# A new order of the side work in a software-pipelined layer-norm, attention and expert-FFN kernel

## The edit

Every piece of misc work keeps its instructions; the slots in which the engines do them change.

| work | slot before | slot after |
|---|---|---|
| V projection and its copies (row b+1) | 3 | 13 |
| row maxima, half 1 (row b), VectorE | 3 | 0 |
| transpose and split of these maxima | 4 | 3 |
| first FFN product, 4 parts | 5, 6, 7, 8 | 4, 5, 6, 7 |
| second FFN product, 4 parts | 9, 10, 10, 11 | 8, 9, 10, 11 |
| first PV part of a half 0 | 5 | 4 |
| second split of Q and first of K, ScalarE | 4, 4 | 4, 5 |
| third split of Q, second rest of K, third split of K, GpSimd | 5, 5, 7 | 5, 6, 8 |
| second split of K, ScalarE | 6 | 7 |
| split of W1, ScalarE and GpSimd | 10, 11 | 8, 9 |
| residual sum, GpSimd | 4 | 10 |
| reciprocals, VectorE | 9 | 7 |
| normalisation, VectorE | 15 | 13 |

On SyncE the gather goes ahead of the loads of the maxima, and the spreading of the reciprocals goes between the two halves of the stack loads.

```diff
@@ -100,11 +100,11 @@
 
 
     PV_PARTS = [[0], [1, 7], [2, 6], [3, 5], [4]]
-    PV_SLOT = {5: (0, 0, 0), 6: (0, 0, 1), 8: (0, 0, 2), 10: (0, 0, 3), 12: (0, 0, 4),
+    PV_SLOT = {4: (0, 0, 0), 6: (0, 0, 1), 8: (0, 0, 2), 10: (0, 0, 3), 12: (0, 0, 4),
                14: (0, 1, 0), 15: (0, 1, 1), 17: (0, 1, 2), 1: (-1, 1, 3), 3: (-1, 1, 4)}
 
-    FFN_SLOTS = [5, 6, 7, 8]
-    FFN2_SLOTS = {9: [0], 10: [1, 2], 11: [3]}
+    FFN_SLOTS = [4, 5, 6, 7]
+    FFN2_SLOTS = [8, 9, 10, 11]
     LOADS = 16 * 2 * 2 * len(RUNS)
     M_LOADS = 16 * 2 * 3
 
@@ -318,7 +318,7 @@
                     sp.dma_start(parts_view((q_parts_dram, k_parts_dram)[qk], half),
                                  parts[64 * half:64 * half + 64, qk, :, :]).then_inc(parts_written[half], 16)
 
-            def load_stack(b, off, half, par, last_use):
+            def load_stack(b, off, half, par, last_use, groups=(0, 1)):
 
 
                 free, written = value(sp, last_use), value(sp, at(32, b, off, 31))
@@ -326,7 +326,7 @@
                     sp.wait_ge(scores_done, free)
                 sp.wait_ge(parts_written[half], written)
                 cols = slice(half * HALF_COLS, (half + 1) * HALF_COLS)
-                for g in range(2):
+                for g in groups:
                     q, k = (dram[half, 0:3 * DH, g * HALF_COLS:(g + 1) * HALF_COLS].rearrange("(c d) n -> d c n", c=3)
                             for dram in (q_parts_dram, k_parts_dram))
                     for q_part, row, n in RUNS:
@@ -401,19 +401,21 @@
                 if has(-1):
                     sp.wait_ge(pv_copied, at(2, b, -1, 1))
                     write_pv(1)
+                if has(-1):
+                    gather(b, -1)
                 if has(0):
                     load_m_rows(b, 0, 1, par)
-                if has(-1):
-                    gather(b, -1)
                 if has(2):
                     for qk in range(2):
                         write_parts(b, qk)
                 if has(-1):
                     write_recips(b)
                 if has(2):
-                    load_stack(b, 2, 0, par, at(SLOTS, b, 0, 8))
+                    load_stack(b, 2, 0, par, at(SLOTS, b, 0, 8), groups=(0,))
                 if has(-1):
                     spread_recips(b)
+                if has(2):
+                    load_stack(b, 2, 0, par, at(SLOTS, b, 0, 8), groups=(1,))
                 if has(1):
                     load_m_rows(b, 1, 0, 1 - par)
                 if has(0):
@@ -499,27 +501,25 @@
                         rest(b, 0)
                         if b != -2:
                             rotate(b, 1)
-                    if k == 4 and has(-1):
-
-                        added, loaded = value(pool, at(1, b, -1, 0)), value(pool, at(16, b, -1, 15))
-                        pool.wait_ge(const_loaded, CONSTS)
-                        pool.wait_ge(ffn_done, added)
-                        pool.wait_ge(res_loaded, loaded)
+                    if k == 5 and has(2):
+                        last_part(b, 0)
+                    if k == 6 and has(2) and b != -2:
+                        rest(b, 1)
+                    if k == 6 and has(3):
+                        pool.wait_ge(var_done, at(1, b, 3, 0))
+                        pool.tensor_tensor(rstd[:, :], var_eps[:, :], minus_half[:, :], ALU.pow)\
+                            .then_inc(rstd_done, 1)
+                    if k == 8 and has(2) and b != -2:
+                        last_part(b, 1)
+                    if k == 10 and has(-1):
+
+                        pool.wait_ge(ffn_done, at(1, b, -1, 0))
+                        pool.wait_ge(res_loaded, at(16, b, -1, 15))
                         if later(v := at(1, b, -2, 0)):
                             pool.wait_ge(out_done, v)
                         pool.tensor_tensor(resid[:, :, :], ffn[1 - par][:, :, :], x_res[:, :, :], ALU.add)\
                             .then_inc(residual_done, 1)
-                    if k == 5 and has(2):
-                        last_part(b, 0)
-                        if b != -2:
-                            rest(b, 1)
-                    if k == 6 and has(3):
-                        pool.wait_ge(var_done, at(1, b, 3, 0))
-                        pool.tensor_tensor(rstd[:, :], var_eps[:, :], minus_half[:, :], ALU.pow)\
-                            .then_inc(rstd_done, 1)
-                    if k == 7 and has(2) and b != -2:
-                        last_part(b, 1)
-                    if k == 11 and has(2):
+                    if k == 9 and has(2):
                         pool.wait_ge(w1_hi_done, at(1, b, 2, 0))
                         pool.tensor_tensor(w1_lo[:, :], w1_sb[:, :], w1_hi[:, :], ALU.subtract)\
                             .then_inc(w1_lo_done, 1)
@@ -582,7 +582,7 @@
                         part(b, 0, 0)
                     if k == 3 and has(-1):
                         copy_pv(b, -1, 1)
-                    if k == 3 and has(1):
+                    if k == 13 and has(1):
                         if b == -1:
                             act.wait_ge(pad_ready, 8)
                         act.wait_ge(v_ps_done, at(1, b, 1, 0))
@@ -593,12 +593,13 @@
                                 ACT.Copy).then_inc(v_done, 1)
                     if k == 4 and has(2):
                         part(b, 0, 1)
+                    if k == 5 and has(2):
                         part(b, 1, 0)
                     if k in FFN_SLOTS and has(1):
                         relu(b, par, FFN_SLOTS.index(k))
-                    if k == 6 and has(2):
+                    if k == 7 and has(2):
                         part(b, 1, 1)
-                    if k == 10 and has(2):
+                    if k == 8 and has(2):
 
                         act.wait_ge(expert_loaded, at(64, b, 2, 63))
                         nc.scalar.activation(w1_hi[:, :], w1_sb[:, :], ACT.Copy).then_inc(w1_hi_done, 1)
@@ -736,12 +737,8 @@
                 for off, i in projections(b, k):
                     if has(off):
                         project(b, off, par if off == 2 else 1 - par, i, has)
-                if k == 3 and has(1):
-                    if has(2):
-                        pe.wait_ge(rope_done, at(4, b, 2, 3))
-                    elif later(v := at(1, b, -2, 0)):
-                        pe.wait_ge(out_done, v)
-
+                if k == 13 and has(1):
+                    pe.wait_ge(m_split, at(8, b, 1, 1))
                     for j in range(NBLK):
                         for r in range(2):
                             last = nc.tensor.matmul(
@@ -750,9 +747,9 @@
                                 wqkv_sb[:, 2 * D:3 * D].rearrange("k (h r c) -> k h r c", r=2, c=2 * DH)[:, :, r, :],
                                 start=True, stop=True)
                     last.then_inc(v_ps_done, 1)
-                if k == 4 and has(0):
-                    if has(1):
-                        pe.wait_ge(v_done, at(2, b, 1, 1))
+                if k == 3 and has(0):
+                    if has(2):
+                        pe.wait_ge(rope_done, at(4, b, 2, 3))
                     else:
                         pe.wait_ge(out_done, at(1, b, -2, 0))
                     transpose_max(b, 0, 1)
@@ -762,21 +759,21 @@
                         if has(0):
                             pe.wait_ge(m_split, at(8, b, 0, 5))
                         else:
-                            pe.wait_ge(v_done, at(2, b, 1, 1))
+                            pe.wait_ge(rope_done, at(4, b, 2, 3))
                         pe.wait_ge(w1_lo_done, at(1, b, 1, 0))
                     else:
                         pe.wait_ge(relu_done, at(FC, b, 1, c - 1))
                     split_product(misc_ps[:, :], w1_hi[:, 128 * c:128 * c + 128], w1_lo[:, 128 * c:128 * c + 128],
                                   1 - par).then_inc(ffn1_done, 1)
                 if k in FFN2_SLOTS and has(1):
-                    if k == 9:
+                    t = FFN2_SLOTS.index(k)
+                    if t == 0:
                         pe.wait_ge(relu_done, at(FC, b, 1, FC - 1))
-                    for t in FFN2_SLOTS[k]:
-                        for c in range(FC):
-                            last = nc.tensor.matmul(misc_ps[:, 128 * t:128 * t + 128],
-                                                    hT[:, c, 128 * t:128 * t + 128], w2_sb[1 - par][:, c, :],
-                                                    start=(c == 0), stop=(c == FC - 1))
-                    if k == 11:
+                    for c in range(FC):
+                        last = nc.tensor.matmul(misc_ps[:, 128 * t:128 * t + 128],
+                                                hT[:, c, 128 * t:128 * t + 128], w2_sb[1 - par][:, c, :],
+                                                start=(c == 0), stop=(c == FC - 1))
+                    if t == TT - 1:
                         last.then_inc(ffn2_done, 1)
                 if k == 12 and has(1):
                     pe.wait_ge(ffn_done, at(1, b, 1, 0))
@@ -785,7 +782,7 @@
```

(12 more changed lines are left out.)

## What the kernel has to compute

```python
xn = layernorm(x)                               # no scale or shift, eps 1e-5
q, k, v = split(xn @ w_qkv)                     # 16 heads of width 8
q, k = apply_rope(q), apply_rope(k)
scores = einsum('bhqd,bhkd->bhqk', q, k) * 8 ** -0.5
attn = softmax(where(causal, scores, finfo.min), axis=-1)
attn_out = einsum('bhqk,bhkd->bhqd', attn, v) @ w_out
e = argmax(mean(xn, axis=1) @ Wr + br)          # one of 8 experts for a whole row
ffn_out = relu(xn @ W1[e] + b1[e]) @ W2[e] + b2[e]
out = x + attn_out + ffn_out
```

## The kernel as it stood

| what | before |
|---|---|
| median of 3 executions | 708.05 us (705.93 to 712.05) |
| the profiled execution | 708.33 us, span 706.6 us |
| PE busy | 592.0 us (84%) |
| DVE busy | 557.6 us (79%) |
| ACT busy | 419.5 us (59%) |
| POOL busy | 401.3 us (57%) |
| 16 DMA engines, main queue | 38.7% |

### Its profile

How to read it: one execution, slowest core, us unless ns; L and a number is a source line. 1 busy time by engine, 2 the same in 40 slices (tenths; PEclk the granted TensorE clock), 3 DMA queues, 4 the chain that set the end, 5 groups by cost and what they waited for, 6 DMA issues and landing times. The chain is left out here.

```text
span 706.6 us, 23338 instructions
## 1 busy us (share of the span) xinstructions
PE 592.0 (84%) x9056; PEld 330.8 (47%) x9056; DVE 557.6 (79%) x1089; ACT 419.5 (59%) x546; POOL 401.3 (57%) x682
## 2 busy tenths in 40 slices
PE   1277898989898998989998998989999998989861
PEld 1144454545445454544545454544545454545421
DVE  4569888888897888879888888889898887685711
ACT  1222666656575666647576666667576665666760
POOL 5432647567574656647574756657484755643460
PEclk9669899999999999999999999999999999999995
DMA  2443424353533345353344535353443535241221
GB/s 73 119 113 91 107 83 140 107 159 98 150 115 115 107 124 156 96 146 104 114 116 124 149 112 154 105 155 105 120 129 112 141 115 151 83 127 59 67 80 63
DMA packets 90886, 80.95 MB, mean 115 GB/s; under 512 B 26510, under 2 KB 74126, under 8 KB 90766
## 3 DMA queue, kind: packets, MB, share of 16 engines
q1 hardware_dynamic: 90778, 79.47, 38.7%
HBM read 52.96 MB, written 25.69 MB: 111 GB/s over the span
## 5 line engine op out<-in xcount | busy, mean ns | idle before, releaser
L853 DVE TENSOR_REDUCE block_max<-ring_ps 128x16 f32<-128x1024 f32 x288 | 346.4, 1216 | 54.2 <-PE ring_ps L681 53.8
L550 ACT ACTIVATE probs<-ring_ps 128x1024 f32<-128x1024 f32 x288 | 291.5, 1025 | 151.0 <-PE ring_ps L644 150.5
L473 POOL TENSOR_SCALAR_AFFINE_SELECT probs<-probs 64x256 f32<-64x256 f32 x512 | 205.5, 418 | 149.0 <-ACT probs L550 125.2
L698 PE MATMUL pv_ps<-probs,v_pad 128*32 128x512 f32 (+7 forms) x2048 | 159.1, 418 | 3.8 <-POOL probs L473 2.0
L644 PE MATMUL ring_ps<-q_stack,k_stack 51*64 51x512 bf16 (+7 forms) x2048 | 118.8, 297 | 2.7 <-DVE block_max L853 0.4
L681 PE MATMUL ring_ps<-k_stack,q_stack 48*64 48x512 bf16 (+7 forms) x2048 | 116.0, 286 | 0.0
L672 PE MATMUL ring_ps<-mask 64*64 64x128 bf16 (+1 forms) x1152 | 67.0, 219 | 22.8 <-ACT probs L550 19.9
L698 PEld LDWEIGHTS pv_ps<-probs,v_pad 128*32 128x32 f32 x2048 | 50.7, 109 | 75.5 <-issue 62.5
L644 PEld LDWEIGHTS ring_ps<-q_stack,k_stack 51*64 51x64 bf16 x2048 | 40.7, 105 | 71.1 <-issue 59.0
L481 POOL TENSOR_TENSOR rope_a<-rope_a,rope_b 128x512 f32<-128x512 f32 x31 | 39.7, 1280 | 56.6 <-DVE rope_b L892 56.6
L776 PE MATMUL misc_ps<-w_sb,hT 128*128 128x128 f32 x512 | 69.9, 285 | 1.0 <-ACT hT L563 1.0
(11 more groups left out here) (72 smaller groups left out, 669.4 us busy)
## 6 DMA issues: line engine op xcount, KB each, us to landing
w_sb<-in_L_ffn_W_dram SPq DMA_DIRECT2D x32, 256.0 KB, 2.9
pv_dram<-pv_sb SPq DMA_DIRECT2D x32, 256.0 KB, 2.3
q_parts_dram<-parts SPq DMA_DIRECT2D x32, 192.0 KB, 3.2
k_parts_dram<-parts SPq DMA_DIRECT2D x32, 192.0 KB, 3.2
k_stack<-k_parts_dram SPq DMA_DIRECT2D x64, 96.0 KB
q_stack<-q_parts_dram SPq DMA_DIRECT2D x64, 96.0 KB
x_in<-in_L_attn_x_dram SPq DMA_DIRECT2D x16, 256.0 KB, 4.6
k_stack<-k_parts_dram SPq DMA_DIRECT2D x64, 64.0 KB
```

Of the source, the lines that this page charges most:

```text
L473: pool.affine_select(out=view, in_=view, compare_op=ALU.is_ge, fill=0.0, base=0, pattern=[[0, view.shape[1]], [1, KB]], channel_multiplier ...
L550: nc.scalar.activation(probs[:, k % 9, :], scores_buf(k)[:, :], ACT.Exp, scale=SCALE)\
L698: last = nc.tensor.matmul(pv_ps[32 * p:32 * p + 32, KB * j:S], v_pad[par][:, j, PH * half + p, :], probs[:, ch, col:col + S - KB * j], sta ...
L853: nc.vector.tensor_reduce(block_max[:, k // 9, k % 9, :], max_buf(k)[:, :].rearrange("q (a c) -> q a c", c=KB), AX.X, ALU.max).then_inc(bl ...
```

## Expected

TensorE was taken to bound the steady rows (36.57 of 40.60 us busy), so only its gaps could go: 1.2 + 0.6 + 0.8 = 2.6 us a row, 39 us, less 10 us, gave 708 - 29 = 679 us, range 666 to 694.

## Measured

New time over old: 0.9601, so faster.

The changed kernel takes 680.51 us (median of 4, 677.33 to 689.19), beside 708.5 us for the kernel before in the same runs: a ratio of 0.9601, 95% interval 0.9549 to 0.9652. One of the four executions, that of 689.19 us, ran in a slower state (clock 0.936 beside 0.952 to 0.957) and is left out of the ratio; the other three have a median of 679.48 us. The profiled execution took 679.48 us, with a span of 677.8 us, 28.8 us less than before.

What follows compares the result with a forecast made beforehand.

Steps and rivals of the forecast that it cites:

- The output projection's wait for the normalised numerators: Output projection, 16 waits of 30.7 us: all but the last row's 12.95 us should go, 1.2 us a row.
- the earlier gather: SyncE: with earlier reciprocals, spreading behind half the stack loads and an earlier product, it should remove the numerators' 17.7 us.
- The transpose's wait for the V copies: Transpose of the maxima, 10.3 us of waits: it now goes first, so about 0.6 us a row goes.
- The mask matmuls' wait for the exponentials in slots behind a short one: After slots 4 and 12, 0.49 us twice a row: slots 4 and 13 get work, about 0.8 us a row goes.
- New waits: VectorE nearly full, ScalarE with copy, split and ReLU in the same slots: 0.7 us a row given back, 10 us.
- late loads only for slot 0: SyncE waits for the later second K split; loads 3 us late for slot 0 would cost 45 us, giving 714 us.
- The rival: From the experiments: VectorE, freed from 557.6 to 522.5 us busy of GpSimd collisions, sets the rows' time; no chance given.

## Review

### Why the prediction was right

The forecast was 679 us with a range of 666 to 694; measured were 680.51 us. **The main cause is the one that was named: TensorE does the same 9056 matmuls, and recurring waits of 44.1 us between them went.** That the total came within 2 us is in part luck: one term was left out, one part of the change was credited with a gain that it did not bring, and one assumption behind the sum was wrong.

- **The output projection's wait for the normalised numerators, forecast as 17.7 us over 15 rows: 17.6 us went** (30.7 to 13.1 us, the rest being the last row). With the chain of gather, reciprocals, spreading and normalisation alone moved up, the kernel took 691.25 us, 17.5 below the 708.73 us of before. As forecast, the last row's 13 us stayed. But the earlier gather, which the forecast named first in this term, was not needed: with it alone put back behind the loads of the maxima in the changed kernel, this wait was 14.7 us, 1.6 us more. Which of the other parts did it was not separated.
- **The transpose's wait for the V copies, forecast 0.6 us a row or 9 us: 9.3 us went** (10.3 us ahead of the transpose of the maxima before, 1.0 us ahead of the transposes of x after).
- **The mask matmuls' wait for the exponentials in slots behind a short one, forecast 0.8 us a row or 12 us: 17.2 us went** (19.9 to 2.7 us, 47 waits to 5). The term counted two waits a row of 0.49 us; shorter ones, such as one of 0.22 us, stood in some rows besides.
- **New waits, forecast 10 us on VectorE and ScalarE: 9.0 us there**, namely 5.5 us of the V projection for the split of the maxima, 1.6 us more for the FFN's ReLU, 1.4 us for block maxima and 0.5 us for the routing scores. **The step that failed is the term it left out, 14.0 us on SyncE.** With the gather ahead of the loads of the maxima, SyncE stands about 2 us until the PV rows have landed, and those loads come late for slot 9, which now begins earlier. The forecast saw late loads only for slot 0, as the way to a slower kernel. With the two put back in their old order and nothing else, these waits were 0.5 us and the kernel took 666.84 us, some 13 us less.
- **Why the total still fitted:** 44.1 less 9.0 less 14.0 is 21.1 us; 4.2 us less busy time of TensorE (592.0 to 587.8) makes it 25.3 of the span's 28.8 us. The last 3.5 us are spread over many waits that changed by about 1 us or less. So the missed 14.0 us were made up by 5.1 us more from the waits that went, and by 4.2 and 3.5 us that no term held.
- **The gains were added up as if each piece would bring its own.** They don't. V in slot 13 alone made the kernel 20.8 us slower (728.93 us): the scores then waited 20.8 us for block maxima, because VectorE stood behind a GpSimd sum and then behind rstd, the transpose waited 9.9 us for the row maxima, and the numerators' wait grew by 7.7 us. With the chain and V moved the kernel took 714.62 us, and with GpSimd's sums moved as well 689.3 us. The forecast gave the new slots of GpSimd no role. With the rest in its old order they are what lets V leave slot 3. With the rest in its new order they are worth only 4 to 5 us: with GpSimd's and ScalarE's work put back, the changed kernel took 684.66 us.
- **The rival, that freeing VectorE (557.6 to 522.5 us busy) made the gain, fell in its plain form.** With that work put back, VectorE's busy time rose to 543.3 us and the time only to those 684.66 us; and with the chain alone moved, 17.5 us were gained at 551.1 us busy. Part of the cost was hidden: the block maxima and the late loads hold up the same scores of slot 9, and only the later one counts (20.2 us for both, 16.5 in the changed kernel).
- **A wait can cost more than its length, for TensorE's clock.** Of the 26.7 us of span between the two kernels with the chain and V moved, without and with GpSimd's new slots, 14.8 us is TensorE's busy time (603.6 to 588.8 us; mean granted clock 0.935 and 0.954). The first had 12 waits of 1.66 to 1.94 us for block maxima, and behind ten of them the clock fell to 0.50 for a short time. The same shows in the change itself: in the kernel before, three waits for numerators were 2.03 us long and the clock fell behind each, while between 100 and 640 us the changed kernel has one such fall, behind a wait of 2.15 us. By 16.2 us of busy time for ten falls, an estimate of 1.6 us each, two falls fewer are some 3 of the 4.2 us above.

### What to carry to other kernels

In a software pipeline that is bound by one engine, list that engine's recurring waits and multiply by the rows. Leave room between a product and its reader: with the multiplication of the numerators left directly ahead of the output projection, the new order put a GpSimd operation beside it, the median multiplication went from 0.66 to 1.59 us, and 17.7 us of waits became 26.6. Read each in-order queue for what newly stands behind a wait for a landing: one gather ahead of six small loads cost some 13 us. And don't judge a piece of a reordering by itself, since moving V alone lost 20.8 us inside a change that won 28.

### What the runs showed of the hardware

- **A small VectorE operation can take as long as the GpSimd sum that started just ahead of it.** The timeline of the kernel before, VectorE and GpSimd:

```profile
362.37 1.28 POOL L510 TENSOR_TENSOR resid<-ffn,x_res 128x512 f32<-128x512 f32 x1
362.40 1.30 DVE L881 CAST m_parts<-m_rest 64x64 bf16<-64x64 f32 x1
363.61 1.17 POOL L491 TENSOR_TENSOR parts<-rope_b,parts 128x512 bf16<-128x512 f32 x1
363.73 1.12 DVE L883 TENSOR_TENSOR m_parts<-m_rest,m_parts 64x64 bf16<-64x64 f32 x1
```

  These are the split of the maxima and the residual sum. The cast of 64x64 took 1.30 us; in the slots without a collision it took 0.19 us. It ended at 363.70, 0.05 us after the residual sum, and the subtraction behind it met the next sum. With the residual sum in slot 10 the mean of these casts fell from 636 to 314 ns. The Trainium skill ("SBUF — State Buffer", section "Who interferes with whom") says that VectorE and GpSimd share one pair of SBUF ports, an exclusive lock, that casts can need it, and that a VectorE instruction with two SBUF inputs contends with a GpSimd instruction that reads SBUF. The trace agrees: 1.30 beside 0.19 us, with both ends together.
- **Larger operations grow too.** The multiplication of the numerators (128x512, both inputs in SBUF) took 0.66 us in the median of its 16 runs in the kernel before, and 1.59 us with the new slots but the old chain, where in one row it starts 0.37 us behind a GpSimd operation of 1.27 us. Either side can lose: in one row of the kernel before it started 0.07 us behind the same operation and took 0.66 us, and that one took 1.87 us.
- **The block maxima did not suffer from this.** They read PSUM, and the mean of one was 1216 ns before and 1214 ns after.
- **A small load costs SyncE as much issue time as a larger one.** Six loads of 4 KB took 3.34 us, 0.56 us each, beside 0.59 us for the 256 KB gather of the numerators. Behind one wait such a group is late as a whole.
- **TensorE's clock fell behind single waits of about 2 us.** It went from 1.00 to 0.50 behind ten of 12 waits of 1.66 to 1.94 us in the kernel with chain and V moved, and behind the three waits of 2.03 us in the kernel before, but not behind those of 0.95 us there. It is no certain consequence: with V alone moved, 12 waits of 1.65 to 1.96 us for block maxima were followed by only three such falls.
- **"issue" can hide a DMA.** Of the 14.0 us put down to it 0.5 us was left when the loads were issued earlier, and with GpSimd's and ScalarE's work put back three waits of the same kind were named `DMA q_stack<-m_parts`.
